# The second convolution's weights laid out by input channel, with one scale for all taps applied where they are split

## What was changed

The weights are given to the kernel in another order: by input channel, then tap (even taps, odd taps, the last), then output channel. So each tap table arrives by one DMA in its final layout, and the turning matmuls with the moves behind them are gone. One power-of-two scale for all taps and channels takes the place of one per output channel: ScalarE squares each table with a sum along the row, VectorE adds the three sums, ScalarE takes the root, one matmul with a diagonal spreads the 128 norms to all partitions, and VectorE takes the largest and forms the scale. The scale is applied where a leaf's weights are split: the ScalarE copy has a scale operand, and the VectorE subtraction becomes a multiply and subtract. The additions to `pair` and `gbc` and the first tap sum stand earlier in VectorE's order, and the first two weight splits one batch earlier in ScalarE's.

```diff
--- before.py
+++ after.py
@@ -49,7 +49,7 @@
 KW = KD * EW * QB
 CW = HB * KW
 W_TOP = 14
-W2_TOP = 11
+W2_TOP = 13
 Y_TOP = 12
 TINY = 1e-18
 EXPO = 0x7F800000
@@ -229,10 +229,10 @@
 
         after_raw = 4 * KD * 2 * N + 2 * CW
         first_x = xa + [carve(work_room, after_raw + i * NB * D, (NB, D))[0] for i in range(G - 2)]
-        first_h32 = [h32, carve(work_room, KD * D * TAPS, (KD, N))[0]]
+        first_h32 = [h32, carve(work_room, 8 * KD * D, (KD, N))[0]]
         first_hh, first_hl = ([t[:, i, :, :].rearrange("p g w -> p (g w)")[:, 0:KD * N].rearrange("p (k n) -> p k n", k=KD)
                                for i in range(XRING)] for t in (chs, cls))
-        assert KD * D * TAPS + KD * N <= after_raw
+        assert 8 * KD * D + KD * N <= after_raw
         x_of = lambda j: first_x[j] if j < G else xa[j % 2]
         h32_of = lambda j: first_h32[j % 2] if j < G else h32
         hh_of = lambda j: first_hh[j % XRING] if j < G else hh
@@ -635,6 +635,7 @@
 
         def act_tap_high(act, p):
 
+            act.wait_ge(s["w2_scaled"], 1)
             act.wait_ge(gbc_ready, 1 + (p >= 9) + (p >= 18))
             act.wait_ge(tap_summed, p // 3 + 1)
             wait(act, prod_ready, 2 * (p - WRING + 1))
@@ -642,7 +643,8 @@
                 act.wait_ge(tap_out[p % WRING], 16 * (p // WRING))
             wh, _ = weights(p)
             for t, n, view in tap_sources(p):
-                last = nc.scalar.activation(wh[:, t:t + n, :, :].rearrange("p t k d -> p t (k d)"), view, ACT.Copy)
+                last = nc.scalar.activation(wh[:, t:t + n, :, :].rearrange("p t k d -> p t (k d)"), view, ACT.Copy,
+                                            scale=w2scale[:, 0:1])
             last.then_inc(tap_high, 1)
 
         def dve_tap_rest(dve, p):
@@ -651,7 +653,8 @@
             wh, wl = weights(p)
             for t, n, view in tap_sources(p):
                 h, o = (w[:, t:t + n, :, :].rearrange("p t k d -> p t (k d)") for w in (wh, wl))
-                last = nc.vector.tensor_tensor(o, view, h, ALU.subtract)
+                last = nc.vector.scalar_tensor_tensor(out=o, in0=view, scalar=w2scale[:, 0:1], in1=h,
+                                                      op0=ALU.mult, op1=ALU.subtract)
             last.then_inc(tap_rest, 1)
 
         def sp_tap_store(sp, p):
@@ -672,39 +675,29 @@
 
 
 
-        raw2 = [carve(work_room, o * D * TAPS, (D, TAPS))[0] for o in range(KD)]
+        tap_squares = carve(work_room, 0, (8 * KD * D,))[0]
+        tables = [(even, slice(0, 8)), (odd, slice(8, 16)), (last_tap, slice(16, TAPS))]
+        flat_table = lambda t: t[:, :, :].rearrange("p t n -> p (t n)") if t is not last_tap else t[:, :]
         early = ring_row(WRING - 1).bitcast(F32)
         raw1, at = carve(early, 0, (KD, D))
         ones, at = carve(early, at, (P,))
-        sdiag = [None, None]
-        sdiag[0], at = carve(early, at, (P,))
-        sdiag[1], at = carve(early, at, (P,))
+        wdiag, at = carve(early, at, (P,))
         diag = [tap_sum[:, 0, ob * P:(ob + 1) * P] for ob in range(KD)]
         sq_junk = sb("sq_junk", [P, D])
         vec = sb("vec", [P, 8, KD])
-        names = "work1 norm2 norm w1max w1pow w1scale w1inv w2max w2pow w2scale w2inv bound cbound"
+        names = "work1 norm2 norm w1max w1pow w1scale w1inv bound cbound"
         small = {n: sb(n, [P, KD]) for n in names.split()}
         veps, root, bn, work = (sb(n, [P, 2, KD]) for n in ("veps2", "root2", "bn2", "work2"))
-        ymax, ypow, yscale, yinv, cpow, cb_max = (sb(n, [P, 1]) for n in ("ymax", "ypow", "yscale", "yinv", "cpow", "cb_max"))
+        ymax, ypow, yscale, yinv, cpow, cb_max, w2sum, w2norm, w2big, w2pow, w2scale, w2inv = (sb(n, [P, 1]) for n in (
+            "ymax", "ypow", "yscale", "yinv", "cpow", "cb_max", "w2sum", "w2norm", "w2big", "w2pow", "w2scale", "w2inv"))
+        w2squares = sb("w2squares", [P, 3])
         wt_bank = [k[:, :, :].rearrange("p g r -> p (g r)").rearrange("p (j c) -> p j c", c=P) for k in kp]
         bound_row = c1p[1][:, :, :].rearrange("p r c -> p (r c)").rearrange("p (k c) -> p k c", c=P)[:, 0:KD, :]
+        norm_row = wt_bank[KD][:, 0, :]
         cb_all = sq_junk
-        s = {n: sem(n) for n in ("cbound_ready cb_out cb_in ones_ready vec_in raw1_in raw2_in0 raw2_in1 id_in dve_step "
+        s = {n: sem(n) for n in ("cbound_ready cb_out cb_in ones_ready vec_in raw1_in raw2_in0 raw2_in1 raw2_in2 id_in dve_step "
                                  "act_step veps_ready root_ready w1_scaled norm_ready diag_ready row_ready "
-                                 "sdiag_ready turned w1_high w1_rest moved pairs_ready").split()}
-
-
-        moves = []
-        for ob in range(KD):
-            cols = slice(ob * P, (ob + 1) * P)
-            for ib in range(KD):
-                for table, start in ((even, 0), (odd, 1)):
-                    t4 = table[:, :, :].rearrange("p t (k d) -> p t k d", k=KD)
-                    for a in range(2):
-                        moves.append(([(ob, ib, start + 8 * a + 2 * i) for i in range(4)], t4[:, 4 * a:4 * a + 4, ib, cols]))
-        moves.append(([(ob, ib, TAPS - 1) for ib in range(KD) for ob in range(KD)],
-                      last_tap[:, :].rearrange("p (j c) -> p j c", c=P)))
-        shares = [0, 0, 2, 5, 8, 11, 14, 17]
+                                 "turned w1_high w1_rest pairs_ready squared w2_summed w2_rooted wdiag_ready norm_spread w2_scaled").split()}
 
 
         gw = shared["gates"]
@@ -757,9 +750,10 @@
             sp.dma_start(raw1[:, :, :], io["conv1_w"].rearrange("(ob p) i k -> p ob (i k)", p=P)).then_inc(s["raw1_in"], 16)
             sp_load(sp, 0)
             sp_load(sp, 1)
-            for ob in range(KD):
-                sp.dma_start(raw2[ob][:, :, :], io["conv2_w"][ob * P:(ob + 1) * P, :, :]).then_inc(s[f"raw2_in{ob}"], 16)
-                for j in (2 + 3 * ob, 3 + 3 * ob, 4 + 3 * ob):
+            for i, (table, taps) in enumerate(tables):
+                sp.dma_start(flat_table(table), io["conv2_w"][:, taps, :].rearrange("p t n -> p (t n)"))\
+                    .then_inc(s[f"raw2_in{i}"], 16)
+                for j in ((2, 3), (4, 5), (6, 7))[i]:
                     sp_load(sp, j)
             bounds = shared["bounds"]
             with nc.allow_non_contiguous_dma(reason="a vector is turned into a row"):
@@ -850,6 +844,15 @@
                 act.wait_ge(s["turned"], u + 1)
                 nc.scalar.activation(w1h[:, :, u * P:(u + 1) * P], wt_bank[u][:, 0:KD, :], ACT.Copy).then_inc(s["w1_high"], 1)
 
+            def tap_norm(i):
+
+                table = tables[i][0]
+                n = 8 * KD * D if i < 2 else KD * D
+                act.wait_ge(s[f"raw2_in{i}"], 16)
+                wait(act, s["squared"], i)
+                nc.scalar.activation(tap_squares[:, 0:n], flat_table(table), ACT.Square,
+                                     accum_out=w2squares[:, i:i + 1]).then_inc(s["squared"], 1)
+
             for i in range(G + 4):
                 if i < G:
                     act_root(act, i)
@@ -858,16 +861,17 @@
                 if i == 1:
                     act.wait_ge(s["veps_ready"], 1)
                     nc.scalar.activation(root[:, :, :], veps[:, :, :], ACT.Sqrt).then_inc(s["root_ready"], 1)
-                if 2 <= i <= len(shares):
-                    for c in range(shares[i - 2], shares[i - 1]):
-                        act.wait_ge(s["turned"], KD + c + 1)
-                        nc.scalar.activation(moves[c][1], wt_bank[(KD + c) % KRING][:, :, :], ACT.Copy).then_inc(s["moved"], 1)
+                if 2 <= i < 5:
+                    tap_norm(i - 2)
+                if i == 5:
+                    act.wait_ge(s["w2_summed"], 1)
+                    nc.scalar.activation(w2norm[:, :], w2sum[:, :], ACT.Sqrt).then_inc(s["w2_rooted"], 1)
                 if i >= 4:
                     act_y_out(act, i - 4)
                 if i < G:
                     act_rows(act, i)
-                if i >= G + 1 and i < G + 3:
-                    act_tap_high(act, i - G - 1)
+                if G <= i < G + 2:
+                    act_tap_high(act, i - G)
             for leaf in range(3):
                 act_high(act, leaf)
 
@@ -935,15 +939,23 @@
                 else:
                     ins.then_inc(s["w1_scaled"], 1)
 
-            def row_power(ob):
-
-                dve.wait_ge(s[f"raw2_in{ob}"], 16)
-                m = small["w2max"][:, ob:ob + 1]
-                link(v.tensor_reduce(m, raw2[ob][:, :, :], AX.XY, ALU.max, apply_absolute_value=True))
-                power_scale(v, link, m, small["w2pow"][:, ob:ob + 1], small["w2scale"][:, ob:ob + 1],
-                            small["w2inv"][:, ob:ob + 1], W2_TOP)
-                v.tensor_scalar(sdiag[ob][:, :], ident[:, :], small["w2scale"][:, ob:ob + 1], None, ALU.mult)\
-                    .then_inc(s["sdiag_ready"], 1)
+            def tap_sum_of_squares():
+
+                dve.wait_ge(s["squared"], 3)
```

(64 more changed lines are left out.)

## The computation

```python
def _conv1d(h, w, pad):
    return lax.conv_general_dilated(h, w, window_strides=(1,), padding=[(pad, pad)], dimension_numbers=('NCH', 'OIH', 'NCH'))
...
xc = jnp.transpose(x, (0, 2, 1))
h = _bn(_conv1d(xc, conv1_w, 0), bn1_g, bn1_b, bn1_m, bn1_v)
h = jax.nn.relu(h)
h = _bn(_conv1d(h, conv2_w, 8), bn2_g, bn2_b, bn2_m, bn2_v)
x_conv = jnp.transpose(jax.nn.relu(h + xc), (0, 2, 1))
...
# layer 0: the input of the layer is relu(layernorm(x)), and x is added to its result
h = jnp.maximum(_layernorm(x, axis=-1), 0.0)
x = x + _L0_gnn_ref(h, adj, ...)
```

## Baseline

| what | value |
|---|---|
| median of 3 runs | 1965.67 us (1962.87 to 1966.98) |
| the profiled execution's own time, and its span | 1964.42 us, 1962.4 us |
| busy over the span: PE, DVE, ACT | 1884.9, 1587.1, 1049.9 us |
| granted TensorE clock, mean | 0.989 |
| PE, DVE and ACT busy, 50 to 60 us | 10.00, 7.20, 9.55 us |
| PE, DVE and ACT busy, 60 to 70 us | 10.00, 4.23, 9.09 us |
| PE, DVE and ACT busy, 90 to 100 us | 2.75, 7.47, 9.26 us |
| PE, DVE and ACT busy, 120 to 140 us | 20.00, 19.34, 6.59 us |
| PE, DVE and ACT busy, 240 to 300 us | 53.05, 57.74, 46.64 us |

### Profiler output for the unedited kernel

How to read it: one execution, slowest core, us unless ns; L and a number is a source line. 1 busy time by engine, 2 the same in 40 slices (tenths; PEclk the granted TensorE clock), 3 DMA queues, 4 the chain that set the end, 5 groups by cost and what they waited for, 6 DMA issues and landing times.

```text
span 1962.4 us, 27509 instructions
## 1 busy us (share of the span) xinstructions
PE 1884.9 (96%) x9114; PEld 938.8 (48%) x9114; DVE 1587.1 (81%) x2110; ACT 1049.9 (53%) x1458; POOL 274.2 (14%) x227
## 2 busy tenths in 40 slices
PE   4898989999999999989999999999999999999997
PEld 4644444444444444444545454545454454545453
DVE  7689997887779769967888888888888888888885
ACT  4835575456455621445555555555555555555553
POOL 1000000000000000002221212131222222122212
PEclk9999999999999999999999999999999999999999
DMA  6223336433643364445635354444535353635341
GB/s 221 87 77 134 116 116 217 152 125 119 225 149 130 113 232 99 123 145 102 125 65 118 75 108 84 97 95 84 108 75 118 71 122 64 121 71 110 83 86 22
DMA packets 264602, 224.86 MB, mean 115 GB/s; under 512 B 142309, under 2 KB 225018, under 8 KB 264282
## 3 DMA queue, kind: packets, MB, share of 16 engines
q1 hardware_dynamic: 246794, 190.05, 39.3%
q10 hardware_dynamic: 17024, 33.56, 4.7%
q0 software_dynamic: 720, 0.41, 0.2%
HBM read 157.39 MB, written 66.59 MB: 114 GB/s over the span
## 4 chain that ended last, share of the span: by engine, by line
PE 54%; DVE 0%; ACT 0%; POOL 0%; POOLq 0%; issue 0%; DVEq 0%; ACTq 0%
PE pg L1761 38%; PE px L1812 9%; PE pu L1789 4%; PE pu L1779 2%; PE pu L1802 2%; POOL al L1430 0%; DVE mg L1653 0%; POOLq L1266 0%; ACT L1513 0%; ACT ah L1518 0%; DVE mg L1650 0%; ACT lin_right L1500 0%; ACT sf L1497 0%; ACT sf L1496 0%; DVE nn L1594 0%
## 5 line engine op out<-in xcount | busy, mean ns | idle before, releaser
L515 PE MATMUL kpair<-chs,wring 128*128 128x512 f16 x1984 | 604.3, 382 | 17.9 <-issue 8.0
L515 PE MATMUL kpair<-cls,wring 128*128 128x512 f16 x992 | 378.5, 382 | 0.0
L515 PEld LDWEIGHTS kpair<-chs,wring 128*128 128x128 f16 x1984 | 193.2, 97 | 257.5 <-issue 30.1
L1430 POOL TENSOR_TENSOR al<-ex,ah 128x512 f16<-128x512 f32 x128 | 163.7, 1279 | 698.4 <-ACT ah L1518 698.4
L1761 PE MATMUL pg<-nh,y_room 128*128 128x512 f16 x768 | 259.8, 379 | 0.1
L1761 PE MATMUL pg<-ch,y_room 128*128 128x512 f16 x768 | 259.8, 379 | 0.0
L429 ACT ACTIVATE chs<-work_room 128x1048 f16<-128x1048 f32 (+1 forms) x104 | 111.8, 1075 | 208.2 <-PE kpair L515 166.0
L1665 DVE SCALAR_TENSOR_TENSOR ex<-ex,mask_t 128x512 f32<-128x512 f32 x128 | 138.0, 1078 | 48.6 <-ACT ex L1513 44.4
L1518 ACT ACTIVATE ah<-ex 128x512 f16<-128x512 f32 x128 | 80.6, 629 | 173.6 <-DVE ex L1665 170.8
L435 DVE TENSOR_TENSOR cls<-work_room,chs 128x1048 f16<-128x1048 f32 (+1 forms) x104 | 129.4, 1245 | 29.7 <-ACT chs L429 29.7
L515 PEld LDWEIGHTS kpair<-cls,wring 128*128 128x128 f16 x992 | 96.8, 98 | 115.1 <-issue 3.3
(11 more groups left out here) (271 smaller groups left out, 3287.3 us busy)
## 6 DMA issues: line engine op xcount, KB each, us to landing
wring<-tap_scratch SPq DMA_DIRECT2D x57, 512.0 KB, 3.6
wring<-tap_scratch SPq DMA_DIRECT2D x24, 768.0 KB, 4.4
conv_scratch<-y_room ACTq DMA_DIRECT2D x8, 2048.0 KB, 11.1
spare<-h_scratch SPq DMA_DIRECT2D x32, 512.0 KB, 5.0
spare<-in_adj SPq DMA_DIRECT2D x64, 256.0 KB, 6.3
out_t<-in_x SPq DMA_DIRECT2D x128, 128.0 KB, 3.0
xc_t<-conv_scratch SPq DMA_DIRECT2D x32, 512.0 KB, 8.7
adj_t<-in_adj SPq DMA_DIRECT2D x64, 256.0 KB, 7.0
```

What stands on the lines that cost most here:

```text
L515: last = nc.tensor.matmul(kp[(2 * leaf + ob) % KRING][:, :, :], w[:, t, k, ob * P:(ob + 1) * P], x[:, :, k, t * QB:(t + E) * QB], start=(i ...
L1430: nc.gpsimd.tensor_tensor(al[m % 2][:, :], ex[m % 2][:, :], ah[m % 2][:, :], ALU.subtract)\
```

## On the chip

New time over old: 0.9953, so close to no change.

| | before | after |
|---|---|---|
| median | 1965.7 us (1962.87 to 1966.98, 5 runs) | 1956.84 us (1955.58 to 1957.34, 5 runs) |
| span of the profiled execution | 1962.4 us | 1954.9 us |
| busy PE, DVE, ACT | 1884.9, 1587.1, 1049.9 us | 1863.7, 1579.4, 1052.2 us |

The ratio is 0.9953, with a 95% interval of 0.9941 to 0.9964: 8.9 us faster by the medians, 7.5 us by the two profiled spans. ScalarE (ACT) has no less work than before, as its busy time shows.

What follows compares the result with a forecast made beforehand. The prediction took ScalarE, with its waits, to pace the start-up. A first product about 9 us earlier, less about 1.7 us given back in group 0, took 1965.67 us to about 1958 us, between 1953 and 1963.

Steps and rivals of the forecast that it cites:

- ScalarE sets the pace of the start-up: Up to the first product, ScalarE works through the batches in order and sets the pace; its last step begins at 96.05 us.
- ScalarE's work hardly shrinks, its waits do: In the start-up, 9.2 us of moves leave ScalarE and 8.7 us of squares with readings come; the gain is in waits.
- late wait for the tap sums: ScalarE's 2.60 us wait before the first weight split disappears because the tap sums are made earlier: up to 2 us gained.
- first term: Before the third batch's rows, the first square falls into ScalarE's 7.15 us wait for VectorE's search, leaving about 3 us gain.
- Taking matmuls off TensorE only keeps it from becoming the next limit: In the start-up, matmuls taken off TensorE only keep it from becoming the next limit; no size was given.
- The first product about 9 us earlier: At the end of the start-up, the gains together let the first product start about 9 us earlier.
- Group 0 gives 1.5 to 2 us back, as VectorE's multiply and subtract is longer: In group 0, nearly full VectorE takes 1272 ns per multiply and subtract for 1220, over 27 leaves and short third taps.
- 1958 us, between 1953 and 1963: Whole kernel: 1965.67 - 9 + 1.7, about 1958 us; chance 0.82 of being faster by over 0.2%.
- Table loads and a lower clock as the way to the other side: Start-up: table loads cost ScalarE 7.7 us, TensorE's lower clock 1 or 2 us; time about 1967 us, no separate chance given.

Runs made afterwards that it cites:

- plain copy: The changed kernel with ScalarE's weight copy without its scale operand, VectorE's multiply and subtract kept: 1956.19 us.
- plain subtraction: The changed kernel with VectorE's subtraction in place of the multiply and subtract, ScalarE's copy keeping its scale operand: 1956.46 us.

## Looking back

### Why the prediction was nearly right, point by point

The main cause of the outcome: the start-up of the kernel before was held by ScalarE and TensorE at the same time, at 8.0 and 8.8 us per batch, and the change takes work or waits off both, so that a batch takes 6.6 us and ScalarE's split of the first product's operands, the last step of the start-up, begins at 85.25 us instead of 96.05. Neither relief does it alone. With TensorE's turning products made light in the kernel before, and VectorE's search for the largest weights and ScalarE's moves out of PSUM left as they were, the time did not change measurably (1964.39 us against 1965.57, measured beside it) and the first split came at 97.14 us. With the search and the moves gone, but TensorE's turning products put back in the changed kernel, and the norms spread early enough not to wait behind them, 3.3 us of the gain were left (1962.29 against 1965.57; 0.8 to 4.5 us by its interval). With both, 8.9 us (1956.84 against 1965.7). How ScalarE's side divides between the search, the moves and the new order is read from traces below; no run takes these apart.

- **ScalarE sets the pace of the start-up.** Right for the kernel before: with lighter turning products there, and so TensorE's load cut from 40.00 to 24.61 busy us of the 40 between 40 and 80 us, ScalarE's stayed at 36.19 and the first products did not come earlier.

- **ScalarE's work hardly shrinks, its waits do.** Right. Up to the split of the first operands it was busy for 66.50 us before and 66.34 us after, and stood for 29.55 and 18.91 us. The terms were 3 us for the wait behind VectorE's search of the weights for their largest value, 4.5 us for moves that go less squares that come, and up to 2 us for the late wait for the tap sums. The wait of 7.15 us behind the search became a square of 3.60 us (estimated: 3.9), and the rows of the third batch began 33.06 - 27.65 = 5.41 us earlier, of which 1.77 us were there already in the batch before (19.35 us against 21.12); that leaves 3.64 us for the first term. From there to the eighth batch the lead grew by 3.17 us, to 8.58 us (64.67 against 73.25): 14 of the 17 moves, about 6.7 us, went and 4.3 us of squares and a root came; a wait of 1.51 us behind VectorE's second search, ahead of the fifth batch, went too, which the prediction had not counted, and a new wait of 1.63 us came in its place. The last 2.2 us came between there and the split. They match the predicted 2 us by luck: the late wait of 2.60 us and three moves went, and waits of 1.04 us for TensorE and longer weight copies came.

- **Taking matmuls off TensorE only keeps it from becoming the next limit.** Right as a condition, but it was given no price, and it carries more than that sentence lets one expect. TensorE was full without a gap from 40 to 80 us. With its old products back, the changed kernel, with the norms spread one batch earlier, lost 1962.29 - 1956.84 = 5.4 us of its gain.

- **The first product about 9 us earlier.** Too small: 10.80 us by the traces. The 1.77 us that the sum did not have are the second batch's rows, which wait for the batch norm vectors to land. That moment moves from run to run: the root behind it began at 17.8 to 18.8 us in six traces with the new layout, and at 18.6 and 19.6 us in two with the old one. In the old layout it carries through: where it came 0.95 us earlier (in the run with lighter turning products), the eighth batch's rows began 73.25 - 72.23 = 1.02 us earlier. In the new one it did not: in three traces with the changed kernel's order of start-up (its own, and those with the plain copy and the plain subtraction) the root began at 17.82, 18.31 and 18.79 us and the eighth batch's rows at 64.67, 64.85 and 64.83 us, as the wait there shrank from 1.63 to 1.25 and 0.81 us. So about 1 us of the 10.80 depends on which execution of the kernel before was traced.

- **Group 0 gives 1.5 to 2 us back, as VectorE's multiply and subtract is longer.** The size is too small by this pair of traces, 3.28 us; over the four traces with the new group 0 and the two with the old one it is 1.5 to 3.3 us, 2.4 by the means. The multiply and subtract took 1278 ns for 1220, and 744 for 684 in the short form, which sums to 2.1 us. With the plain subtraction on VectorE in its place, 3.05 us came back in the trace, but 1.69 of them because TensorE's granted clock was 1.00 instead of 0.88 at the end of group 0; the 1.36 us that are left agree with the cause, and are hardly more than the 1.08 us between traces of one code. With the plain copy on ScalarE 0.48 us came back, inside that spread. In medians of 4 executions (1956.46 and 1956.19 us) the two variants could not be told apart. So the cause is likely and not shown.

- **1958 us, between 1953 and 1963.** Measured 1956.84. By this pair of traces two terms were too small by 1.8 and 1.6 us, one on either side, and so the net by the traces, 7.5 us, is near the predicted 9 - 1.7 = 7.3; that they cancel is luck. The medians differ by 8.9 us; the profiled execution of the kernel before, 1964.42 us, was a short one beside its median of 1965.7.

- **Table loads and a lower clock as the way to the other side.** The loads did not come: ScalarE's timeline has its two table loads, at 7.75 and 10.12 us, and none with the squares or with the roots between them. The Trainium skill says, under "ScalarE: Activation LUTs", section "Table sets: the hidden batching unit", that functions are loaded as sets, so that two functions of one set need one load. This trace agrees: three squares ran between roots without a load. The lower clock did come: the mean granted clock was 0.83 between 40 and 80 us instead of 1.00, and some matmuls of the first convolution, at the lower of the two levels, took 0.63 us for 0.38, after TensorE had stood for 2.1 to 2.7 us. It cost little. ScalarE had to wait for those products only at the end, for 0.36, 0.42 and 0.26 us; and TensorE came to the product that spreads the norms behind a convolution at the lower clock, which is part of the wait in the next point.

- **Not seen:** the norms' way over TensorE (one matmul spreads them to all partitions) puts a wait of VectorE and so of ScalarE into the start-up, 1.63 us before the last batch's rows. It is small because TensorE has only a convolution and a turn ahead of that matmul: with the turning products put back ahead of it in the queue it grew to 8.67 us, and the kernel took 1968.74 us, longer than the kernel before.

### What to carry to other kernels

When two engines are full side by side, price each relief by what the other still needs per batch, and expect the whole gain only if both shrink; a run that lightens one engine alone can show no gain at all and still not mean that its load is free. Look at the waits behind a small instruction that needs another engine's queue: a single matmul costs what is queued ahead of it. Before a difference of a few us between two traces is put down to an edit, compare traces that have the same code in that stretch, and the granted clock in it: here they differed by 1.08 us, and a stretch at the full clock looked like 1.69 us of gain.

### What the runs showed of the hardware

ScalarE's copy became longer by its scale operand, which lies in memory: 1041 to 1134 ns over 1024 elements and 616 to 711 ns over 512, 93 and 95 ns. The Trainium skill says the same under "ScalarE: Activation LUTs", section "What ACT_TABLE_LOAD costs": each such operand adds about 93 ns; these traces agree. A 32-bit turning product of 128x128 went through TensorE as two matmul instructions that took 0.22 us each of its time (24 of them from 54.42 to about 59.8 us), as much as a 16-bit matmul over 512 columns (0.215 us from one to the next in the first convolution).
